# Self-attention scores of a decoder layer: each head's 64 rows in a row tile of their own, four score banks and two transposing banks

## The chip, the cores and the metric

The kernel runs on one core of one Trainium2 chip. The metric is the device time of one execution in microseconds (us). TensorE is called PE here, VectorE DVE, ScalarE ACT, GpSimd POOL and SyncE SP. PEld is the weight loading of TensorE.

## What is computed

A decoder layer: self-attention, cross-attention over 1601 context rows, and a mixture of 64 experts, each followed by a layer norm. The change is in the self-attention, which is, cut down, the following (x is 4 x 256 x 256, 32 query heads of 64 in 8 groups of 4, each group with one key head and one value head):

```
qkv = x @ qkv_w.T + qkv_b                        # 256 -> 3072 columns
q = rope(qkv[..., :2048])  -> (b, t, 8, 4, 64)
k = rope(qkv[..., 2048:2560]) -> (b, t, 8, 64);  v = qkv[..., 2560:] -> (b, t, 8, 64)
logits = einsum('bqhmd,bkhd->bhmqk', q, k) / 8   # masked: causal, window of 128
m = max(logits);  e = exp(logits - m)
w = e / (sum(e) + exp(sink - m))                 # one sink per head
x = layernorm(x + einsum('bhmqk,bkhd->bqhmd', w, v) @ out_w.T + out_b)
```

## The kernel before

`self_attention` loops over the 4 batches, one after the other, and every engine has a program written out by hand; they meet in counting semaphores. The 256 tokens of a batch are two tiles of 128 queries. With the window, tile 0 sees 128 keys and tile 1 sees 256. In a batch, the work goes in three stretches.

Projection: PE makes the 3072 columns in chunks of 512 for each tile (L254), DVE and POOL add the bias and rotate, PE transposes the rotated chunks into one of three banks `turn` (L240), and ACT copies them to `qT` (L500) and `kT` (L504). A 128-row piece of `qT` holds two heads, one in partitions 0 to 63 and the other in 64 to 127. `k_twice` holds each key head twice, so that its transpose has the keys in both halves. `kT` has two column blocks per key head: one with the keys in the upper partitions and zeros in the lower, one the other way round, which DVE zeroes once (L330, L331). So one matmul over 128 rows gives the scores of both heads side by side.

Attention: a loop over the 8 groups. `scores(g)` on PE fills three banks `score`: unit 0 has tile 0 of all four heads (4 x 128 keys), units 1 and 2 tile 1 of two heads each (2 x 256 keys). In each bank a bf16 matmul with the identity first writes the mask (L273), then the fp32 products are added (L277). `maxima(g)` on DVE takes each unit's row maxima (L384), scales them to `negm` (L388) and makes `sink_arg` (L391). `exponentials(g)` on ACT does one Exp per head and tile with its row sum (L521), then the sink's (L526). `denominators(g)` on DVE makes `rden` (L402), POOL multiplies the probabilities by it (L472). `turn_probs(g)` on PE transposes them in three fills of the `turn` banks (L288), `copy_probs(g)` on DVE copies these out (L410), and for every second group `weigh_values` multiplies by the values (L299) into the two `proj` banks, the two groups in column tiles of 64, and ACT copies the result (L533).

The order on each engine is fixed. PE does, in step g, `scores(g+2)`, after every second group `weigh_values`, and `turn_probs(g)`. DVE does `maxima(g)`, `denominators(g-1)`, `copy_probs(g-2)`. I call a round of this loop by the group whose scores and maxima it makes, "step G": PE has `scores(G)` and `turn_probs(G-2)` in it; steps 4 and 6 have `weigh_values` between them. `scores(G)` of a unit waits until the exponentials of the same unit of group G-1 have left the bank (`exp_done`):

```
pe.wait_ge(exp_done, at(b, N_UNITS, max(n - 2, 0)))        # before, n = 3 g + u
```

Output: PE multiplies by the output weights (L320), DVE adds and normalizes (L424 to L436), and the next batch begins.

Cross-attention and the experts follow, from about 450 us on; nothing of them is changed.

Of the kernel before, what the change touches and what calls it, by code (L numbers as in the profile page):

```python
# [78 lines left out]
def self_attention(nc, dram, keep):  # L79
# [3 lines left out]
    N_UNITS = G_UNITS * N_GROUPS  # L83
# [3 lines left out]
    TR_FILLS = T_FILLS + N_UNITS  # L87
# [4 lines left out]
    with ExitStack() as ctx:  # L92
# [32 lines left out]
        kT = sb("kT", [P, N_KV, 2, T])  # L125
# [17 lines left out]
        turn = [psum(f"turn{i}", [P, CHUNK]) for i in range(3)]  # L143
        score = [psum(f"score{i}", [P, CHUNK]) for i in range(G_UNITS)]
# [7 lines left out]
        kT_zeroed = sem("kT_zeroed")  # L152
# [62 lines left out]
        def _(pe):  # L215
            for s in (proj_done, turn_done, score_done, pv_done, out_done):
                pe.sem_inc(s, 1)
            with pe.Fori(0, B) as b:
                def claim_turn(f):

                    if f < 3:
                        pe.wait_ge(probs_copied, at(b, N_UNITS, 0))
                    elif f < T_FILLS + 3:
                        pe.wait_ge(turn_copied, at(b, T_FILLS, f - 2))
                    else:
                        pe.wait_ge(probs_copied, at(b, N_UNITS, f - T_FILLS - 2))

                def turn_qk(i):
# [3 lines left out]
                    for part in range(1 if c < Q_CHUNKS else 2):  # L232
                        f = q * (Q_CHUNKS + 2) + c + part
                        claim_turn(f)
                        for n in range(4):
# [4 lines left out]
                            mm = nc.tensor.transpose(turn[f % 3][:, n * P:(n + 1) * P], piece, keep.ident[:, :])  # L240
# [24 lines left out]
                def scores(g):  # L265

                    for u in range(G_UNITS):
                        n = g * G_UNITS + u
                        pe.wait_ge(exp_done, at(b, N_UNITS, max(n - 2, 0)))
                        heads = range(4) if u == 0 else range(2 * u - 2, 2 * u)  # L270
                        q, w = (0, P) if u == 0 else (1, 2 * P)
                        m = masks_bf[:, 0:P] if u == 0 else masks_bf[:, P:KEYS]
                        nc.tensor.matmul(score[u][:, :], ident_bf[:, :],  # L273
                                         m.unsqueeze(1).broadcast_to([P, len(heads), w]), start=True, stop=False)
                        pairs = range(heads[0] // 2, (heads[-1] + 1) // 2)
                        for e, pair in enumerate(pairs):
                            mm = nc.tensor.matmul(score[u][:, e * 2 * w:(e + 1) * 2 * w],  # L277
                                                  qT[:, g * Q_MULT // 2 + pair, q * P:(q + 1) * P],
                                                  kT[:, g, :, 0:w], start=False, stop=(pair == pairs[-1]))
                        mm.then_inc(score_done, 1)  # L280

                def turn_probs(g):
                    pe.wait_ge(normed, at(b, N_GROUPS, g + 1))
                    for u in range(G_UNITS):
                        f = T_FILLS + g * G_UNITS + u
                        claim_turn(f)
                        for m in range(Q_MULT):
                            mm = nc.tensor.transpose(turn[f % 3][:, m * P:(m + 1) * P],  # L288
                                                     probs[:, g % 3, m, u * P:(u + 1) * P], keep.ident[:, :])
                        mm.then_inc(turn_done, 1)  # L290

                def weigh_values(pair):

                    pe.wait_ge(probs_copied, at(b, N_UNITS, (2 * pair + 2) * G_UNITS))
# [9 lines left out]
                pe.wait_ge(kT_zeroed, 2)  # L304
# [21 lines left out]
        def _(dve):  # L326
# [3 lines left out]
            nc.vector.memset(kT[0:DH, :, 1, :], 0.0).then_inc(kT_zeroed, 1)  # L330
            nc.vector.memset(kT[DH:P, :, 0, :], 0.0).then_inc(kT_zeroed, 1)  # L331
            dve.wait_ge(consts_in, 16 * N_CONSTS)
            with dve.Fori(0, B) as b:
# [45 lines left out]
                def maxima(g):  # L379
                    for u in range(G_UNITS):  # L380
                        n = g * G_UNITS + u
                        dve.wait_ge(score_done, at(b, N_UNITS, n + 1))
                        q, lo, hi = (0, 0, 4) if u == 0 else (1, 2 * u - 2, 2 * u)
                        nc.vector.tensor_reduce(mx[:, g % 3, q, lo:hi],  # L384
                                                score[u][:, :].rearrange("p (h k) -> p h k", h=hi - lo), AX_X, ALU.max)\
# [1540 lines left out]
```

## Time and profile before

| what | before |
|---|---|
| median of three runs | 1402.22 us (1402.14 to 1406.92) |
| the profiled execution: its own time | 1408.18 us |
| its span | 1406.4 us |
| mean granted TensorE clock | 0.944 |
| busy: PE, DVE, ACT, POOL | 1231.0, 956.7, 653.3, 436.2 us |

Busy time is the time in which an engine works on an instruction; the span is the time from the first to the last one. A share of busy time is a mean over stretches with different limits, so the rows below are taken from the attention stretch of the first batch, which the other three repeat (the first `scores` of the third batch stand at 264.75 us, those of the first at 46.99 us, two batches earlier).

### The profile page before, as it was taken

The page shows a single profiled execution, that of the slowest core. Times are in us where ns is not written, and L with a number is a line of the kernel's source. Part 1 is how long each engine was busy: PE and PEld are TensorE (multiplying, and loading weights), DVE is VectorE, ACT ScalarE, POOL GpSimd, SP SyncE. Part 2 cuts the span into 40 slices and gives each one's busy share as a digit, 9 for nine tenths or more (in the row PEclk, how much of TensorE's full clock was granted, in tenths as well). Part 3 has the DMA queues.
Part 4 walks back from the last instruction along what each step waited for, and adds up shares of the span by engine and source line. Part 5 has one row for each costly group of instructions (what it writes and reads, how often), then busy time and mean ns, then how long its engine had stood idle before and what let it go on. Part 6 is the DMA issues. An engine that isn't in the chain of part 4 may idle for free. (4 is left out here: it accounts for less than half of the span.)

```text
span 1406.4 us, 24468 instructions
## 1 busy us (share of the span) xinstructions
PE 1231.0 (88%) x7660; PEld 778.1 (55%) x7660; DVE 956.7 (68%) x1904; ACT 653.3 (46%) x1553; POOL 436.2 (31%) x526
## 2 busy tenths in 40 slices
PE   7889899898897598989799879999897699999996
PEld 3445455455455473456445654466343588888884
DVE  6765774774782487868675968767782567767776
ACT  2541450550460275668366846666565233333331
POOL 4444443452551370025100620044000034343432
PEclk9899899899898699999899999999998699999999
DMA  8000000000000001000100010000000333233320
GB/s 308 16 1 0 15 0 0 15 0 0 0 0 24 20 2 48 2 2 2 49 1 2 2 49 2 1 1 1 1 2 0 107 103 125 105 105 109 121 98 30
DMA packets 19531, 51.65 MB, mean 37 GB/s; under 512 B 3629, under 2 KB 7597, under 8 KB 19311
## 3 DMA queue, kind: packets, MB, share of 16 engines
q1 hardware_dynamic: 15965, 39.49, 8.2%
q10 hardware_dynamic: 3474, 11.00, 2.1%
q8 instruction: 50, 0.82, 0.3%
q14 instruction: 42, 0.34, 0.1%
HBM read 49.16 MB, written 1.32 MB: 36 GB/s over the span
## 5 line engine op out<-in xcount | busy, mean ns | idle before, releaser
L1422 ACT ACTIVATE probs<-xscore 128x512 f32<-128x512 f32 (+1 forms) x416 | 225.2, 593 | 117.9 <-PE xscore L895 115.9
L1145 DVE TENSOR_REDUCE mx_part<-wide 128x1 f32<-128x448 f32 x352 | 198.1, 619 | 22.2 <-PE wide L862 21.3
L1609 PE MATMUL gate_up<-h_parts,w_parts 128*128 128x512 f32 x792 | 195.8, 397 | 3.8 <-DVE w_parts L1659 3.8
L1609 PEld LDWEIGHTS gate_up<-h_parts,w_parts 128*128 128x128 f32 x792 | 151.6, 192 | 38.3 <-issue 4.2
L1766 POOL TENSOR_TENSOR act_w<-prod,mix_w 128x512 f32<-128x512 f32 x66 | 107.3, 1626 | 191.9 <-DVE prod L1718 162.8
L895 PE MATMUL xscore<-qTx,kTx 128*128 128x256 bf16 (+1 forms) x832 | 138.0, 283 | 23.8 <-DVE qTx L1170 13.5
L915 PE MATMUL outs<-probs,v 128*32 128x256 f32 (+2 forms) x1792 | 144.4, 397 | 0.1
L521 ACT ACTIVATE probs<-score,negm 128x128 f32<-128x128 f32 (+1 forms) x256 | 103.7, 427 | 61.8 <-DVE negm L388 61.8
L472 POOL TENSOR_TENSOR probs<-probs,rden 128x512 f32<-128x512 f32 x64 | 92.5, 1466 | 127.8 <-DVE rden L402 127.8
L895 PEld LDWEIGHTS xscore<-qTx,kTx 128*128 128x128 bf16 (+1 forms) x832 | 63.7, 100 | 121.9 <-ACT probs L1422 81.5
L1802 ACT ACTIVATE th<-gate_up 128x512 f32<-128x512 f32 x66 | 39.5, 598 | 173.7 <-PE gate_up L1609 173.7
L862 PE MATMUL wide<-kTx,qT 128*128 128x448 bf16 (+1 forms) x448 | 107.6, 341 | 2.3 <-ACT v L1412 1.9
L1621 PE MATMUL y_sum<-act_parts,w_parts 128*128 128x512 f32 x396 | 104.2, 399 | 5.0 <-ACT act_parts L1814 2.6
L277 PE MATMUL score<-kT,qT 128*128 128x256 f32 (+1 forms) x256 | 106.8, 522 | 0.0
L254 PE MATMUL proj<-w_qkv,xT 128*128 128x512 f32 x192 | 91.8, 612 | 10.5 <-DMA b_qkv<-in_qkv_b 9.0
L457 POOL TENSOR_TENSOR y_sin<-hT,sin 128x256 f32<-128x256 f32 x80 | 91.0, 1159 | 31.7 <-DVE hT L360 31.7
L1715 DVE SCALAR_TENSOR_TENSOR gated<-th,gate_up 128x512 f32<-128x512 f32 x66 | 45.5, 689 | 76.2 <-ACT th L1802 76.1
L384 DVE TENSOR_REDUCE mx<-score 128x2 f32<-128x512 f32 (+1 forms) x96 | 66.1, 688 | 37.2 <-PE score L277 36.4
L1621 PEld LDWEIGHTS y_sum<-act_parts,w_parts 128*128 128x128 f32 x396 | 74.5, 189 | 23.6 <-ACT act_parts L1814 4.5
L762 PE MATMUL wide<-w_kv,ctxT 128*128 128x256 f32 (+1 forms) x272 | 75.0, 402 | 5.9 <-DVEq L1023 5.9
L410 DVE COPY probsT<-turn 128x512 f32<-128x512 f32 x96 | 59.8, 683 | 25.7 <-PE turn L288 25.7
L915 PEld LDWEIGHTS outs<-probs,v 128*32 128x32 f32 (+2 forms) x1792 | 35.4, 108 | 67.2 <-issue 35.2
(179 smaller groups left out, 2030.6 us busy)
## 6 DMA issues: line engine op xcount, KB each, us to landing
mix_w<-mix_rows SPq DMA_DIRECT2D x33, 512.0 KB, 3.9
weights<-in_pairs SPq DMA_DIRECT2D x33, 384.0 KB, 4.1
ctxT<-in_ctxT SPq DMA_DIRECT2D x3, 1601.0 KB, 6.8
w_qkv<-in_qkv_wT ACTq DMA_DIRECT2D x3, 1024.0 KB, 9.9
w_out<-in_out_wT ACTq DMA_DIRECT2D x1, 2048.0 KB, 20.3
ctxT<-in_ctxT ACTq DMA_DIRECT2D x1, 1601.0 KB, 21.9
b_qkv<-in_qkv_b ACTq DMA_DIRECT2D x3, 512.0 KB, 10.9
xT<-in_xT SPq DMA_DIRECT2D x4, 256.0 KB, 2.8
```

The lines of the kernel that those rows point to most:

```text
L254: mm = nc.tensor.matmul(proj[j % 2][:, :], xT[:, k, q * P:(q + 1) * P], w_qkv[:, k, c * CHUNK:(c + 1) * CHUNK], start=(k == 0), stop=(k == ...
L277: mm = nc.tensor.matmul(score[u][:, e * 2 * w:(e + 1) * 2 * w], qT[:, g * Q_MULT // 2 + pair, q * P:(q + 1) * P], kT[:, g, :, 0:w], start= ...
L472: op = nc.gpsimd.tensor_tensor(p, p, rden[:, g % 3, q, :].unsqueeze(2).broadcast_to([P, Q_MULT, hi - lo]), ALU.mult)
L521: op = nc.scalar.activation(probs[:, g % 3, m, q * P:q * P + w], score[u][:, e * w:(e + 1) * w], ACT.Exp, bias=negm[:, g % 3, q, m:m + 1], ...
L862: nc.tensor.matmul(max_bank(g, i)[:, 0:cols], qT0[:, h, q * P:(q + 1) * P], kT[:, h, lo:lo + cols], start=True, stop=True).then_inc(wide_d ...
L895: mm = nc.tensor.matmul(score[pair][0:n, e * T:(e + 1) * T], kT[:, g * GH + j, t * P:t * P + n], qT[:, g % 2, j, :], start=True, stop=True)
L915: mm = nc.tensor.matmul(outs[32 * j:32 * j + V_COLS, side_, :], v1[0:rows, v_tile, g * GH + j, :], probs[0:rows, (slot + j // 2) % 6, j % ...
L1145: nc.vector.tensor_reduce(mx_part[:, q, e, c - 1:c] if c else mx[:, q, e, 0:1], max_bank(g, i)[:, 0:cols], AX_X, ALU.max).then_inc(mx_read ...
L1422: nc.scalar.activation(probs[0:n, m % 6, :, :].rearrange("p e t -> p (e t)"), score[pair][0:n, :], ACT.Exp).then_inc(exp_done, 1)
L1609: mm = nc.tensor.matmul(gate_up[:, c, s, :], w_parts[:, slot, w, lo:lo + P], h_parts[:, h, k, c * HALF:(c + 1) * HALF], start=(i == 0), st ...
L1621: mm = nc.tensor.matmul(y[:, c, d, :], w_parts[:, slot, w, GU + d * P:GU + (d + 1) * P], act_parts[:, c, a, :], start=(first and i == 0), ...
L1766: nc.gpsimd.tensor_tensor(act_w[:, c, :], prod[:, c, :], mix_w[:, slot, c * HALF:(c + 1) * HALF], ALU.mult)\
```

## The change

Each head's product now contracts over its own 64 partitions: `kT` has one block per key head, with the keys in both halves and no zeros, and the matmuls of the two heads of a pair ("side" 0 and 1) read partitions 0 to 63 or 64 to 127 and write to different banks. The four banks of `score` are indexed by tile q and side; of tile 0 each holds 2 x 128 keys, of tile 1 2 x 256. So there are two score units per group in place of three, `turn` has two banks in place of three, and all four mask matmuls of a group stand ahead of its products. The two zeroing instructions are gone, and a key chunk is copied to `kT` by one ACT instruction of 128 partitions in place of two of 64. In the diff's core, lines that only rename counters are left out:

```
@@
-    N_UNITS = G_UNITS * N_GROUPS
+    N_FILLS = G_UNITS * N_GROUPS
+    N_SCORES = QT * N_GROUPS
+    N_TURN = 2
@@
-        kT = sb("kT", [P, N_KV, 2, T])
+        kT = sb("kT", [P, N_KV, T])
@@
-        turn = [psum(f"turn{i}", [P, CHUNK]) for i in range(3)]
-        score = [psum(f"score{i}", [P, CHUNK]) for i in range(G_UNITS)]
+        turn = [psum(f"turn{i}", [P, CHUNK]) for i in range(N_TURN)]
+        score = psum("score", [P, QT, 2, CHUNK])
@@ def claim_turn(f)
-                    if f < 3:
-                        pe.wait_ge(probs_copied, at(b, N_UNITS, 0))
-                    elif f < T_FILLS + 3:
-                        pe.wait_ge(turn_copied, at(b, T_FILLS, f - 2))
+                    if f < N_TURN:
+                        pe.wait_ge(probs_copied, at(b, N_FILLS, 0))
+                    elif f < T_FILLS + N_TURN:
+                        pe.wait_ge(turn_copied, at(b, T_FILLS, f - N_TURN + 1))
                     else:
-                        pe.wait_ge(probs_copied, at(b, N_UNITS, f - T_FILLS - 2))
+                        pe.wait_ge(probs_copied, at(b, N_FILLS, f - T_FILLS - N_TURN + 1))
@@ def scores(g)
-                    for u in range(G_UNITS):
-                        n = g * G_UNITS + u
-                        pe.wait_ge(exp_done, at(b, N_UNITS, max(n - 2, 0)))
-                        heads = range(4) if u == 0 else range(2 * u - 2, 2 * u)
-                        q, w = (0, P) if u == 0 else (1, 2 * P)
-                        m = masks_bf[:, 0:P] if u == 0 else masks_bf[:, P:KEYS]
-                        nc.tensor.matmul(score[u][:, :], ident_bf[:, :],
-                                         m.unsqueeze(1).broadcast_to([P, len(heads), w]), start=True, stop=False)
-                        pairs = range(heads[0] // 2, (heads[-1] + 1) // 2)
-                        for e, pair in enumerate(pairs):
-                            mm = nc.tensor.matmul(score[u][:, e * 2 * w:(e + 1) * 2 * w],
-                                                  qT[:, g * Q_MULT // 2 + pair, q * P:(q + 1) * P],
-                                                  kT[:, g, :, 0:w], start=False, stop=(pair == pairs[-1]))
+                    for q in range(QT):
+                        pe.wait_ge(exp_done, at(b, N_SCORES, max(g * QT + q - 1, 0)))
+                        w = (q + 1) * P
+                        m = masks_bf[:, 0:P] if q == 0 else masks_bf[:, P:KEYS]
+                        for side in range(2):
+                            nc.tensor.matmul(score[:, q, side, 0:2 * w], ident_bf[:, :],
+                                             m.unsqueeze(1).broadcast_to([P, 2, w]), start=True, stop=False)
+                    for q in range(QT):
+                        w = (q + 1) * P
+                        for e in range(2):
+                            for side in range(2):
+                                r = slice(side * DH, (side + 1) * DH)
+                                mm = nc.tensor.matmul(score[:, q, side, e * w:(e + 1) * w],
+                                                      qT[r, g * Q_MULT // 2 + e, q * P:(q + 1) * P],
+                                                      kT[r, g, 0:w], start=False, stop=(e == 1))
                         mm.then_inc(score_done, 1)
@@ def maxima(g)
-                        nc.vector.tensor_reduce(mx[:, g % 3, q, lo:hi],
-                                                score[u][:, :].rearrange("p (h k) -> p h k", h=hi - lo), AX_X, ALU.max)\
+                        nc.vector.tensor_reduce(mx[:, g % 3, q, :].rearrange("p (e s) -> p s e", s=2),
+                                                score[:, q, :, 0:2 * w].rearrange("p s (e k) -> p s e k", e=2), AX_X, ALU.max)\
@@ ACT, key chunks
-                            for s in range(2):
-                                rows, lo = slice(s * DH, (s + 1) * DH), 4 * (c - Q_CHUNKS)
-                                op = nc.scalar.activation(kT[rows, lo:lo + 4, s, q * P:(q + 1) * P], src[rows], ACT.Copy)
+                            lo = 4 * (c - Q_CHUNKS)
+                            op = nc.scalar.activation(kT[:, lo:lo + 4, q * P:(q + 1) * P], src, ACT.Copy)
```

On PE, before, the scores of group 2 stand so in the program (`score<-masks_bf,ident_bf` is a mask, `score<-kT,qT` a product over both heads of a pair, with its moving columns; a bracket names the counters waited for, and REGISTER_ALU rows compute a wait's value):

```order
L273 MATMUL score<-masks_bf,ident_bf 128x512 [waits exp_done]
L277 MATMUL score<-kT,qT 128x256 x2
L269 REGISTER_ALU
L273 MATMUL score<-masks_bf,ident_bf 128x512 [waits exp_done]
L277 MATMUL score<-kT,qT 128x512
L269 REGISTER_ALU
L273 MATMUL score<-masks_bf,ident_bf 128x512 [waits exp_done]
L277 MATMUL score<-kT,qT 128x512
```

A unit's mask waits for its own bank's exponentials, and its products follow at once. After, the same group:

```order
L274 MATMUL score<-masks_bf,ident_bf 128x256 [waits exp_done]
L274 MATMUL score<-masks_bf,ident_bf 128x256
L270 REGISTER_ALU
L274 MATMUL score<-masks_bf,ident_bf 128x512 [waits exp_done]
L274 MATMUL score<-masks_bf,ident_bf 128x512
L281 MATMUL score<-kT,qT 128x128 x4
L281 MATMUL score<-kT,qT 128x256 x4
```

Both masks, with both waits, now stand ahead of the first product; the second wait is for the last exponentials of the group before. There are eight products in place of four, of 128 or 256 columns in place of 256 or 512.

On DVE, before, the maxima of group 0 and the start of those of group 1:

```order
L384 TENSOR_REDUCE mx<-score 128x4 [waits score_done]
L388 TENSOR_SCALAR negm<-mx 128x4 [waits mx_ready]
L382 REGISTER_ALU
L384 TENSOR_REDUCE mx<-score 128x2 [waits score_done]
L388 TENSOR_SCALAR negm<-mx 128x2 [waits mx_ready]
L382 REGISTER_ALU
L384 TENSOR_REDUCE mx<-score 128x2 [waits score_done]
L388 TENSOR_SCALAR negm<-mx 128x2 [waits mx_ready]
L391 TENSOR_TENSOR sink_arg<-negm,sinks 128x8 [waits negm_ready]
L382 REGISTER_ALU
L384 TENSOR_REDUCE mx<-score 128x4 [waits score_done]
```

After:

```order
L384 TENSOR_REDUCE mx<-score 128x2x2 [waits score_done]
L388 TENSOR_SCALAR negm<-mx 128x4 [waits mx_ready]
L383 REGISTER_ALU
L384 TENSOR_REDUCE mx<-score 128x2x2 [waits score_done]
L388 TENSOR_SCALAR negm<-mx 128x4 [waits mx_ready]
L391 TENSOR_TENSOR sink_arg<-negm,sinks 128x8 [waits negm_ready]
L383 REGISTER_ALU
L384 TENSOR_REDUCE mx<-score 128x2x2 [waits score_done]
```

There are two maxima per group; the first has 512 elements per partition as before, the second 1024 from two banks.

## Rows read from the trace of the kernel before

**Rows 1.** The page: busy us of each engine, share of the span, instructions.

```profile
...
PE 1231.0 (88%) x7660; PEld 778.1 (55%) x7660; DVE 956.7 (68%) x1904; ACT 653.3 (46%) x1553; POOL 436.2 (31%) x526
...
```

**Rows 2.** Busy us of each engine in two stretches, and the granted clock.

```profile
core 0: us, PE busy (x) PEld busy (x) DVE busy (x) ACT busy (x) POOL busy (x), PEclk, DMA share, GB/s
...
61.96:66.62 4.66, 4.66 (x26) 3.09 (x24) 4.52 (x10) 2.23 (x14) 2.89 (x2) 1.00 0.01 2
66.62:74.04 7.42, 7.42 (x36) 3.85 (x36) 5.95 (x16) 5.69 (x28) 4.65 (x4) 1.00 0.01 2
...
```

**Rows 3.** Timeline of PE: start, us, what, how often, idle before it.

```profile
...
66.84 1.03 PE L277 MATMUL score<-kT,qT 128*128 128x256 f32 x4
...
67.70 0.38 PE L273 MATMUL score<-masks_bf,ident_bf 128*128 128x512 bf16 x1
...
69.00 1.02 PE L277 MATMUL score<-kT,qT 128*128 128x512 f32 x2
...
69.95 2.79 PE L299 MATMUL proj<-probsT,v 128*64 128x512 f32 x12
...
72.67 1.53 PE L288 MATMUL turn<-ident,probs 128*128 128x128 f32 x12
...
```

**Rows 4.** Groups of instructions by line and shape: busy us, mean ns of one.

```profile
...
L384 DVE TENSOR_REDUCE mx<-score 128x4 f32<-128x512 f32 x32 | 22.0, 688 | 24.6 <-PE score L277 24.1
...
L1145 DVE TENSOR_REDUCE mx_part<-wide 128x1 f32<-128x448 f32 x352 | 198.1, 619 | 22.2 <-PE wide L862 21.3
...
L288 PEld LDWEIGHTS turn<-ident,probs 128*128 128x128 f32 x384 | 42.2, 140 | 25.7 <-POOL probs L472 12.1 <-issue 11.9 <-DVE probsT L410 0.7
...
```

**Rows 5.** Timeline of DVE, ACT and POOL in a step with weigh_values.

```profile
...
69.46 0.58 DVE L388 TENSOR_SCALAR negm<-mx 128x4 f32<-128x4 f32 x1
...
70.21 0.37 ACT L521 ACTIVATE probs<-score,negm 128x128 f32<-128x128 f32 x1 [1.73 <-DVE negm L388]
...
70.67 0.17 DVE L388 TENSOR_SCALAR negm<-mx 128x2 f32<-128x2 f32 x1
...
71.60 0.49 ACT L521 ACTIVATE probs<-score,negm 128x256 f32<-128x256 f32 x1
...
72.28 2.89 POOL L472 TENSOR_TENSOR probs<-probs,rden 128x512 f32<-128x512 f32 x2 [2.27 <-DVE rden L402]
...
73.39 0.24 ACT L526 ACTIVATE sink_exp<-sink_arg 128x8 f32<-128x8 f32 x1
...
73.47 1.89 DVE L410 COPY probsT<-turn 128x512 f32<-128x512 f32 x3 [1.26 <-PE turn L288]
...
```

**Rows 6.** Timeline of the start of the attention stretch.

```profile
...
44.52 2.41 ACT L504 ACTIVATE kT<-turn 64x512 f32<-64x512 f32 x4 [3.90 <-PE turn L240]
...
46.99 0.61 PE L273 MATMUL score<-masks_bf,ident_bf 128*128 128x512 bf16 x1 [1.65 <-ACT kT L504]
...
49.34 0.69 DVE L384 TENSOR_REDUCE mx<-score 128x4 f32<-128x512 f32 x1 [6.03 <-PE score L277]
...
57.70 0.69 DVE L384 TENSOR_REDUCE mx<-score 128x4 f32<-128x512 f32 x1
...
```

**Rows 7.** Windows of the start, of an idle stretch, and of what follows it.

```profile
46.99:52.63 5.64, 5.64 (x11) 3.04 (x12) 1.73 (x4) 1.73 (x9) 0.00 (x0) 0.57 0.01 1
...
90.70:92.76 2.06, 0.00 (x1) 0.01 (x1) 2.06 (x5) 1.06 (x6) 1.83 (x2) 1.00 0.00 0
93.00:96.00 3.00, 3.00 (x8) 0.72 (x7) 1.05 (x2) 0.00 (x0) 2.66 (x3) 0.50 0.00 0
...
```

**Rows 8.** Timeline of the end of the attention stretch.

```profile
...
87.27 0.69 DVE L384 TENSOR_REDUCE mx<-score 128x4 f32<-128x512 f32 x1
...
92.76 4.49 PE L299 MATMUL proj<-probsT,v 128*64 128x512 f32 x12 [2.07 <-DVE probsT L410]
...
101.69 2.80 PE L299 MATMUL proj<-probsT,v 128*64 128x512 f32 x12 [1.14 <-DVE probsT L410]
...
105.77 6.50 PE L320 MATMUL proj<-w_out,oT 128*128 128x256 f32 x29 [1.28 <-ACT oT L533]
...
```

More of the change, by code:

```diff
@@ L239, in turn_qk @@
                                 piece = k_twice[:, q, part * 4 + n, :, :].rearrange("p s d -> p (s d)")
-                            mm = nc.tensor.transpose(turn[f % 3][:, n * P:(n + 1) * P], piece, keep.ident[:, :])
+                            mm = nc.tensor.transpose(turn[f % N_TURN][:, n * P:(n + 1) * P], piece, keep.ident[:, :])
                         mm.then_inc(turn_done, 1)
@@ L292, in weigh_values @@
                 def weigh_values(pair):
-                    pe.wait_ge(probs_copied, at(b, N_UNITS, (2 * pair + 2) * G_UNITS))
+                    pe.wait_ge(probs_copied, at(b, N_FILLS, (2 * pair + 2) * G_UNITS))
                     if pair:
@@ L379, in maxima @@
                 def maxima(g):
[L380 to L383, printed above, removed]
-                        nc.vector.tensor_reduce(mx[:, g % 3, q, lo:hi],
-                                                score[u][:, :].rearrange("p (h k) -> p h k", h=hi - lo), AX_X, ALU.max)\
+                    for q in range(QT):
+                        n, w = g * QT + q, (q + 1) * P
+                        dve.wait_ge(score_done, at(b, N_SCORES, n + 1))
+                        nc.vector.tensor_reduce(mx[:, g % 3, q, :].rearrange("p (e s) -> p s e", s=2),
+                                                score[:, q, :, 0:2 * w].rearrange("p s (e k) -> p s e k", e=2), AX_X, ALU.max)\
                           .then_inc(mx_ready, 1)
-                        dve.wait_ge(mx_ready, at(b, N_UNITS, n + 1))
-                        nc.vector.tensor_scalar(negm[:, g % 3, q, lo:hi], mx[:, g % 3, q, lo:hi], -SM_SCALE, None, ALU.mult)\
+                        dve.wait_ge(mx_ready, at(b, N_SCORES, n + 1))
+                        nc.vector.tensor_scalar(negm[:, g % 3, q, :], mx[:, g % 3, q, :], -SM_SCALE, None, ALU.mult)\
                           .then_inc(negm_ready, 1)
-                    dve.wait_ge(negm_ready, at(b, N_UNITS, (g + 1) * G_UNITS))
+                    dve.wait_ge(negm_ready, at(b, N_SCORES, (g + 1) * QT))
                     nc.vector.tensor_tensor(sink_arg[:, g % 3], negm[:, g % 3],
@@ L497, in _ @@
                         act.wait_ge(turn_done, at(b, TR_FILLS, f + 1))
-                        src = turn[f % 3][:, :].rearrange("p (n t) -> p n t", n=4)
+                        src = turn[f % N_TURN][:, :].rearrange("p (n t) -> p n t", n=4)
                         if c < Q_CHUNKS:
@@ L508, in exponentials @@
                 def exponentials(g):
-                    for u in range(G_UNITS):
-                        n = g * G_UNITS + u
-                        act.wait_ge(negm_ready, at(b, N_UNITS, n + 1))
-                        if u == 0:
+                    for q in range(QT):
+                        n, w = g * QT + q, (q + 1) * P
+                        act.wait_ge(negm_ready, at(b, N_SCORES, n + 1))
+                        if q == 0:
                             if g >= 3:
@@ L516, in exponentials @@
                                 act.wait_ge(den_ready, at(b, N_GROUPS, g - 2))
-                            heads, q, w = range(4), 0, P
-                        else:
-                            heads, q, w = range(2 * u - 2, 2 * u), 1, 2 * P
-                        for e, m in enumerate(heads):
-                            op = nc.scalar.activation(probs[:, g % 3, m, q * P:q * P + w], score[u][:, e * w:(e + 1) * w],
+                        for m in range(Q_MULT):
+                            e, side = m // 2, m % 2
+                            op = nc.scalar.activation(probs[:, g % 3, m, q * P:q * P + w], score[:, q, side, e * w:(e + 1) * w],
                                                       ACT.Exp, bias=negm[:, g % 3, q, m:m + 1], scale=SM_SCALE,
```

11 lines of the change are left out of this document (4 added, 7 removed).

## The prediction

> **What bounds the kernel now.** The change lies in the attention stretch, so I read the page first and then that stretch. The page has PE busy for 1231.0 us of the span, more than any other engine [rows 1], but that is a mean over three stages. The table by windows cuts out one step without and one with `weigh_values`: PE is busy for all of the 4.66 us and all of the 7.42 us [rows 2], so in the middle of the attention PE sets the pace, at 12.08 us for two groups. DVE is not far behind: 4.52 + 5.95 = 10.47 us in the same two stretches [rows 2]. ACT has 2.23 + 5.69 = 7.92 us. So PE can give at most 1.6 us per two groups before DVE's work alone is longer.
>
> The PE rows give its prices. Four fp32 passes of 256 columns take 67.70 - 66.84 = 0.86 us, 0.215 each (an fp32 product counts as two instructions, or passes); a pass of 512 takes 0.43. From 67.70 to 69.00 lie two masks and two passes of 512, so a mask of 512 takes (1.30 - 0.86) / 2 = 0.22 us. The twelve passes of `weigh_values` start at 69.95, and the transposes behind them at 72.67 [rows 3]. Twelve times 0.43 would be 5.16 us and they took 2.72, so two column tiles of 64 do work at once. Going over to them cost 69.95 - (69.00 + 0.86) = 0.09 us and coming back 2.72 - 6 x 0.43 = 0.14 us.
>
> **What the change takes off PE.** Per group, masks are 1536 columns before and after, 0.66 us. The products stream 2 x 256 + 2 x 512 = 1536 columns in two passes before, 2.58 us; after, 4 x 128 + 4 x 256 = 1536 again. The columns do not get fewer; only if the two row tiles work side by side does the time halve, to 0.43 for tile 0 and 0.86 for tile 1. No row has a row tile. The nearest is the column tile, which ran two at a time, and I take that; both ends of the range for the products are 1.29 us (side by side) and 2.58 us (not). A middle value: the weight loads of the transposes are busy 42.2 us for 384, 0.11 each [rows 4]; after, there are 16 loads per group instead of 8, and if they go one by one while the products of a pair would need one pass of 0.11 us per two loads, tile 0 takes 8 x 0.11 = 0.88 us in place of 0.43.
>
> The Trainium skill, "TensorEngine Tiling (Array Packing)", section "Key Properties", says that different tiles load weights and multiply in parallel, and that changing the tiling mode drains TensorE; by that rule the products are 1.29 us, and not 1.72. The column tiles' rows agree with both halves of it. The same page's "PSUM Bottleneck" speaks against the change: tiling makes TensorE faster and not what empties PSUM. By it the 1.6 us that DVE leaves would be a ceiling.
>
> **What it makes serial.** This is the term that decides. Before, a unit's mask and products waited for the same unit's exponentials, so while ACT worked on units 1 and 2, PE wrote unit 0 of the next group. After, both masks stand ahead of the first product, and the second mask waits for the last exponential of the group before. PE is in order, so the products of tile 0, and behind them DVE's first maximum, start only when ACT has finished the whole group before. The loop is closed: maximum, exponentials, mask, product, maximum. I count one round from the start of DVE's first maximum in a step (0):
>
> - first maximum 0.69 (the 512-element row [rows 4]), `negm` 0.04 later for 0.17, ACT 0.17 behind it (70.21 after 69.46 + 0.58) [rows 5]: exponentials from 1.07;
> - four of 128 columns: 71.60 - 70.21 = 1.39, to 2.46. The second maximum has 1024 elements. The slope from 448 to 512 elements is (688 - 619) / 64 = 1.08 ns [rows 4], so 1.24 us; it ends at 2.2, with `negm` and ACT's 0.17 at 2.55;
> - four of 256 columns: 73.39 - 71.60 = 1.79, and 0.14 until the last row sum is read: 4.5;
> - the two masks of tile 1, 0.44: 4.95 (those of tile 0 went earlier); change of mode 0.1, products of tile 0 0.43: 5.5; 0.2 until DVE has them: **5.7 us**.
>
> A step without `weigh_values` thus cannot be shorter than 5.7 us. PE's other work fits in it, with a hole: `turn_probs` makes two fills by about 1.7, and the third must wait for the first copy, since there are two banks now. The copies stand behind `rden` on DVE. In the trace POOL starts 72.28 - 70.67 = 1.61 us after the second `negm`, with the third maximum (0.69) and its small instructions between [rows 5]; without that maximum it is 0.8 us after a maximum's end, so `rden` is at 3.0, the first copy at 3.65, the third fill from 3.75 to 4.2. PE is idle from 1.7 to 3.75.
>
> A step with `weigh_values` is set by PE: products of tile 1 end at 0.65, then 0.1 + 2.58 + 0.14 to 3.47, two fills to 4.37, the first copy from 4.15 to 4.8 (1.89 for three [rows 5]), the third fill 4.9 to 5.35, masks 0.66, mode 0.1, products 0.43, 0.2 to DVE: **6.8 us**. Here the third `turn` bank would have saved 0.5.
>
> So two groups take 12.5 us in place of 12.08, although PE has 2.6 us less to do.
>
> **The start.** Four copies to `kT` take 2.41 us ahead of the first mask [rows 6]; two of 128 partitions take 1.2: gain 1.2 us. But at that point PE runs at the lower clock, 1.2 GHz: the window from 46.99 to 52.63 has 0.57 [rows 7]. Before, PE was then busy without a gap and the clock rose in the first group. After, PE stands from the end of `scores(0)` until the exponentials of group 0 are done, some 3.5 us, and again in group 1, since no transposes are due yet. I take these two rounds at 1.2 GHz: the tile 1 products take 1.7 us and delay the second maximum by 0.8, masks and products of the next tile 0 take 0.87 more: 5.7 + 0.8 + 0.87 = 7.4 us each. First maximum: before 2.35 us after the first mask (49.34 - 46.99) [rows 6], after 2.6, but 1.2 earlier: at 48.4.
>
> Steps 0 to 6 then take 7.4 + 7.4 + 5.7 + 5.7 + 6.8 + 5.7 + 6.8 = 45.5 us; before, DVE's first maximum of group 7 came at 87.27 [rows 8], 37.9 after 49.34. That is +7.6, with the start -0.9.
>
> **The clock in the middle.** PE's idle stretch before `weigh_values` at 92.76 is 2.07 us; behind it the granted clock was 0.50, and `weigh_values` took 4.49 in place of 2.79 us [rows 7, 8]. The other three batches show the same. Gaps of 1.14 and 1.28 us [rows 8] were not followed by a fall. The new gap, 1.7 to 3.75, is as long as the one that was. Where the clock falls, the third fill, the masks of tile 1 and the products of tile 0 take twice as long: +1.4 us. Half of the three such steps: +2.1 us per batch (ends 0 and 4.2).
>
> **The end.** From group 7's first maximum to the output matmuls it was 105.77 - 87.27 = 18.5 us [rows 8]. After, PE makes a fill until 4.2 and can begin `weigh_values` at 5.1, so it may keep its clock; then POOL's last multiplication (done at 9.4) is next, and the whole is 2.7 us shorter; if the clock has fallen, nothing is won. Half: -1.3. Two `turn` banks cost 0.2 there, the two zeroings stand ahead of DVE's first work, which waits for constants anyway, and in the projection a chunk's four passes of 512 (1.7 us) lie between two fills, while a copy takes 0.6, so two banks do.
>
> **The sum.** Per batch -0.9 + 7.6 + 2.1 - 1.3 = +7.5 us, four batches **+30 us**. On the profiled execution (1408.18 us, span 1406.4) that gives 1438; that execution is 6 us above the median, so I put it on the median: 1402.2 + 30 = 1432.
>
> **The rivals.**
> - *Weight loads one by one, or the clock falling in nearly every round* (14 in 100). For it: 16 loads per group at 0.11 us. Tile 0 costs 0.45 more in five warm rounds and 0.9 in two cold ones, +4 per batch; with a fall in all three steps and no gain at the end +3.4 more: +15, so 1402 + 60 = 1462 at the worst, 1448 with either one.
> - *The row tiles do not overlap* (10 in 100), that is, the change does not do what it says. Against it: the column tiles [rows 3]. Tile 1's products end 0.85 later and tile 0's 0.43: 6.8 and 8.0 us for the two kinds of step, 9.9 for the cold ones; 56 us in place of 45.5, +18 per batch, 1474, less where the busier PE keeps its clock: 1460.
> - *The clock stays up* (10 in 100), also in the first two rounds. Seven steps take 5 x 5.7 + 2 x 6.8 = 42.1, +4.2; start -1.4, end -2.7: 0 per batch, 1402, and up to 1410 if only the middle is warm.
> - *PE's saved time is passed on* (6 in 100), on the other side. If I am wrong that the loop is closed, two groups fall to DVE's 10.5 us, 1.6 less: over three pairs and four batches -19, with the `kT` copies (-5) 1378. It decides from a round of 5.2 us downward; my round needs 3.3 us of exponentials alone and 1.5 of maxima and waits, so only a hidden overlap of mask and exponentials would do it.
>
> **How the numbers follow.** Forecast 60 in 100, 1432, by itself 1416 to 1448. A measurement of this kernel tells about 0.5% from no change, 7 us: 1395 to 1409 is the same. Slower 0.60 + 0.14 + 0.10 + 0.02 of the warm case = 0.86, same 0.08, faster 0.06. The range for 8 in 10 goes from 1407, leaving out the faster case and the better half of the warm one, to 1458, leaving out the upper ends of the two slow ones.
>
> **What would show it.** In the new trace: the products with two starts at a time, a group in 1.3 us (else the overlap is wrong); DVE's first maxima 5.7 and 6.8 us apart in the middle of the stretch and 7.4 at its start; PE's idle time ahead of the mask of tile 1, released by ACT's exponentials, as a new entry in its waits, some 4 us in each of the first two rounds; the third fill waiting for DVE's copy; a granted clock below 0.944. It would be wrong if the masks of tile 1 did not wait, that is, if `exp_done` came before PE gets there.

## The result, and the profile after

The changed kernel takes 1433.49 us (median of four, 1432.65 to 1435.14) against 1402.18 us (1399.76 to 1406.92): ratio 1.0221, 95% interval 1.0192 to 1.0249. It is slower by 31 us, the prediction was 1432. Its profiled execution took 1435.14 us, with a span of 1433.3 us and a granted clock of 0.931.

The self-attention holds all of it, and nearly all of that is its attention stretch. Counted from the span's start, the output matmuls of the fourth batch began at 433.03 us before and at 464.01 us after, 31.0 later. What follows, which is unchanged, took 973.4 us before and 969.3 after in the two profiled executions, so their spans differ by only 26.9 us; the medians are 31.3 us apart. The busy times on the page, which answer to [rows 1]:

```profile
PE 1218.4 (85%) x7948; PEld 772.9 (54%) x7948; DVE 939.0 (66%) x1838; ACT 644.2 (45%) x1537; POOL 436.4 (30%) x526
```

PE did 12.6 us less and DVE 17.7 us less than before. PE, DVE and ACT have less to do and POOL has the same, and the kernel is slower: the time went into waits. The timeline of PE in the first batch (start, us, what, how often, idle before it) answers to [rows 3, 6]:

```profile
47.56 1.46 PE L274 MATMUL score<-masks_bf,ident_bf 128*128 128x256 bf16 x4 [0.76 <-ACT kT L503]
...
52.71 0.39 PE L274 MATMUL score<-masks_bf,ident_bf 128*128 128x256 bf16 x2 [1.26 <-ACT probs L518]
54.95 1.03 PE L274 MATMUL score<-masks_bf,ident_bf 128*128 128x512 bf16 x2 [1.85 <-ACT probs L518]
...
59.69 0.61 PE L274 MATMUL score<-masks_bf,ident_bf 128*128 128x256 bf16 x2 [0.83 <-ACT probs L518]
62.35 1.03 PE L274 MATMUL score<-masks_bf,ident_bf 128*128 128x512 bf16 x2 [2.05 <-ACT probs L518]
...
71.80 1.09 PE L292 MATMUL turn<-ident,probs 128*128 128x128 f32 x8
74.52 0.66 PE L292 MATMUL turn<-ident,probs 128*128 128x128 f32 x4 [1.63 <-DVE probsT L410]
75.01 1.09 PE L274 MATMUL score<-masks_bf,ident_bf 128*128 128x256 bf16 x4
76.03 1.58 PE L281 MATMUL score<-kT,qT 64*128 64x128 f32 x16
77.54 2.80 PE L303 MATMUL proj<-probsT,v 128*64 128x512 f32 x12
80.27 1.09 PE L292 MATMUL turn<-ident,probs 128*128 128x128 f32 x8
81.81 0.66 PE L292 MATMUL turn<-ident,probs 128*128 128x128 f32 x4 [0.44 <-DVE probsT L410]
```

In the first two rounds PE stands until ACT's exponentials (L518) let the masks go, those of tile 0 (1.26 and 0.83 us) and then those of tile 1 (1.85 and 2.05 us); in the middle it stands for 1.63 us ahead of the third fill, until DVE's first copy (L410) frees one of two banks. Sixteen passes of products take 77.54 - 76.03 = 1.51 us with the change of mode, where they took 2.58 + 0.1. DVE's first maxima of the same batch, first two, then those of groups 3 to 5 and the last:

```profile
50.22 0.69 DVE L384 TENSOR_REDUCE mx<-score 128x4 f32<-128x512 f32 x1 [5.45 <-PE score L281]
57.20 0.69 DVE L384 TENSOR_REDUCE mx<-score 128x4 f32<-128x512 f32 x1 [4.06 <-PE score L281]
...
71.05 0.69 DVE L384 TENSOR_REDUCE mx<-score 128x4 f32<-128x512 f32 x1 [0.76 <-PE score L281]
...
76.79 0.69 DVE L384 TENSOR_REDUCE mx<-score 128x4 f32<-128x512 f32 x1 [0.89 <-PE score L281]
...
83.80 0.69 DVE L384 TENSOR_REDUCE mx<-score 128x4 f32<-128x512 f32 x1 [0.61 <-PE score L281]
...
98.18 0.69 DVE L384 TENSOR_REDUCE mx<-score 128x4 f32<-128x512 f32 x1 [0.61 <-PE score L281]
```

Before, a batch went from the first to the last of these in 37.9 us [rows 6, 8]. Over the four batches the mean was 38.18 and is now 46.90. Windows of the same stretch (us; busy of PE, PEld, DVE, ACT, POOL; granted clock; DMA), which answer to [rows 7]:

```profile
54.00:56.00 2.00, 1.04 (x4) 0.21 (x4) 0.00 (x0) 1.00 (x5) 0.00 (x0) 0.57 0.00 0
56.00:58.00 2.00, 2.00 (x14) 1.83 (x16) 0.77 (x2) 0.00 (x0) 0.00 (x0) 0.50 0.00 0
...
66.00:68.00 2.00, 2.00 (x10) 1.57 (x8) 1.64 (x4) 1.26 (x7) 0.00 (x0) 0.51 0.00 0
68.00:70.00 2.00, 1.21 (x9) 0.70 (x8) 1.81 (x5) 1.79 (x9) 1.66 (x2) 1.00 0.01 4
```

The clock is at its lower level, 1.2 GHz, from about 55 to 68 us, into the third round. In the second batch it was there through all three rounds: the windows from 162 to 184 us have 0.50. In the kernel before it was back at 2.4 GHz by about 52 us, in the first round, and stayed there until 92 us.

### The profile page after: what moved, and what is told of

The parts are those of the page before. It is cut to its first block and busy times, and to the rows that moved or that the text cites. A ratio compares the mean times of both kernels' runs of the same rounds, so it can differ in the third digit from the quotient of the medians.

```text
span 1433.3 us, 24926 instructions
## 1 busy us (share of the span) xinstructions
PE 1218.4 (85%) x7948; PEld 772.9 (54%) x7948; DVE 939.0 (66%) x1838; ACT 644.2 (45%) x1537; POOL 436.4 (30%) x526
## 5 line engine op out<-in xcount | busy, mean ns | idle before, releaser
L518 ACT ACTIVATE probs<-score,negm 128x128 f32<-128x128 f32 (+1 forms) x256 | 103.9, 426 | 97.8 <-DVE negm L388 97.7
L384 DVE TENSOR_REDUCE mx<-score 128x4 f32<-128x512 f32 x64 | 61.3, 958 | 77.1 <-PE score L281 77.1
L292 PE MATMUL turn<-ident,probs 128*128 128x128 f32 x384 | 58.7, 290 | 30.4 <-DVE probsT L410 30.4
L410 DVE COPY probsT<-turn 128x512 f32<-128x512 f32 x96 | 62.8, 685 | 30.6 <-PE turn L292 29.7
L292 PEld LDWEIGHTS turn<-ident,probs 128*128 128x128 f32 x384 | 42.9, 146 | 56.1 <-DVE probsT L410 39.5
```

The source lines that it names most:

```text
L292: mm = nc.tensor.transpose(turn[f % N_TURN][:, m * P:(m + 1) * P], probs[:, g % 3, m, u * P:(u + 1) * P], keep.ident[:, :])
L518: op = nc.scalar.activation(probs[:, g % 3, m, q * P:q * P + w], score[:, q, side, e * w:(e + 1) * w], ACT.Exp, bias=negm[:, g % 3, q, m:m ...
```

## The experiments

All kernels are measured by the same yardstick: us between DVE's first maxima of neighbouring groups in the third batch, the mean over four batches from the first to the last, and the time. The ratios are to executions of the kernel before that were made alongside each kernel; their medians lie between 1402.18 and 1406.04 us. In the second batch of e5 the clock fell twice in the middle of the stretch (steps of 6.27, 7.53, 6.42 and 7.38 us), which is in its mean.

| kernel | steps, third batch | mean of batch | median us | ratio (95%) |
|---|---|---|---|---|
| before | 4.91 3.78 5.90 5.15 6.58 5.39 6.56 | 38.18 | 1402.18 | 1 |
| changed | 6.77 7.40 6.46 5.74 7.01 5.74 7.02 | 46.90 | 1433.49 | 1.0221 (1.0192 to 1.0249) |
| e1 masks by tile | 4.58 5.69 10.0 6.32 7.31 5.85 7.31 | 46.38 | 1426.2 | 1.0155 (1.0110 to 1.0200) |
| e2 before, two turn banks | 4.47 3.79 6.61 5.99 8.08 6.11 8.07 | 43.21 | 1422.68 | 1.0148 (1.0101 to 1.0195) |
| e3 before, masks first | 5.61 6.62 5.75 5.92 7.41 5.74 7.42 | 43.99 | 1426.87 | 1.0165 (1.0123 to 1.0208) |
| e4 sides apart | 7.13 7.55 6.60 5.76 7.11 5.76 7.11 | 47.43 | 1435.21 | 1.0217 (1.0170 to 1.0264) |
| e5 values between fills | 7.26 7.05 6.45 5.74 6.50 5.74 6.50 | 46.21 | 1435.25 | 1.0217 (1.0181 to 1.0253) |
| e6 busy start | 5.85 5.62 5.61 5.74 7.01 6.55 7.82 | 43.98 | 1419.75 | 1.0116 (1.0081 to 1.0151) |
| e7 both rounds open | 4.67 5.36 8.56 5.16 6.47 5.60 6.38 | 42.65 | 1423.75 | 1.0144 (1.0115 to 1.0173) |
| e8 open and busy | 5.43 5.17 6.39 5.16 6.47 5.60 6.37 | 40.63 | 1410.64 | 1.0050 (1.0030 to 1.0071) |
| e9 same, end repaired | 6.56 4.30 6.38 5.17 6.48 5.60 6.37 | 40.85 | 1407.46 | 1.0028 (1.0009 to 1.0047) |
| e10 before, busy | 3.78 3.78 5.84 5.16 6.57 5.39 6.56 | 37.08 | 1388.49 | 0.9887 (0.9862 to 0.9912) |
| e11 e9, all busy | 4.30 5.17 6.38 5.17 6.46 5.61 6.37 | 39.46 | 1403.64 | 0.9998 (0.9979 to 1.0017) |
| e12 one row tile | 9.94 9.94 10.17 6.91 8.31 8.52 11.57 | 68.40 | 1523.64 | 1.0833 (1.0803 to 1.0862) |

**e1**, the changed kernel with the products inside the loop over tiles:

```
                         for side in range(2):
                             nc.tensor.matmul(score[:, q, side, 0:2 * w], ident_bf[:, :], ...)
-                    for q in range(QT):
-                        w = (q + 1) * P
                         for e in range(2):
```

> The changed kernel, but in each group the masks and products of tile 0 stand ahead of the masks and products of tile 1, so that only tile 1 waits for the last exponentials of the group before. Theory 1 (the closed round of maximum, exponentials, mask and product is the loss): the round of tile 1 is then 5.2 us (masks 0.44, mode 0.1, products 0.86, 0.2, maximum 1.24, 0.38, exponentials 1.93), a step without weigh_values falls from 5.75 to about 5.2, one with it from 7.0 to about 6.6, and the first two from 7.4 to about 5.8; the seven steps of a batch take 40.4 us in place of 46.9, the kernel 1408 us (1402 to 1418). Theory 2 (two turn banks and the changes of tiling mode are the loss): nothing is won, two more changes of mode per group cost 0.2 us, 1433 to 1440 us.

It came to 1426.2, far from 1408 and above the expected range. In the third batch the first two rounds shrank to 4.58 and 5.69 us, but the third grew to 10.0 (8.8 in the first two batches), so the three together took 20.3 us in place of 20.6. The third is where the first transposes of probabilities join PE's work, and from 284 to 296 us the windows have a clock of 0.50. In the middle the steps without `weigh_values` did not fall (5.8 to 5.9 where the clock was up), and those with it grew from 7.0 to 7.3. PE's rows show the wait behind the steps in the middle:

```profile
427.11 1.09 PE L290 MATMUL turn<-ident,probs 128*128 128x128 f32 x8
429.90 0.66 PE L290 MATMUL turn<-ident,probs 128*128 128x128 f32 x4 [1.70 <-DVE probsT L408]
430.39 0.38 PE L274 MATMUL score<-masks_bf,ident_bf 128*128 128x256 bf16 x2
430.71 0.71 PE L279 MATMUL score<-kT,qT 64*128 64x128 f32 x8
```

The scores follow the third fill at once, and that one waits for DVE's first copy. DVE does the copy behind both maxima and the reciprocal, and its next maximum needs those scores:

```profile
425.62 0.69 DVE L382 TENSOR_REDUCE mx<-score 128x4 f32<-128x512 f32 x1 [0.18 <-PE score L279]
...
429.15 1.29 DVE L408 COPY probsT<-turn 128x512 f32<-128x512 f32 x2
...
431.47 0.69 DVE L382 TENSOR_REDUCE mx<-score 128x4 f32<-128x512 f32 x1 [0.18 <-PE score L279]
```

That is a second closed round: maxima, reciprocal, copy, third fill, scores, maxima. It takes 431.47 - 425.62 = 5.85 us, about as long as the one over the mask.

**e2**, the kernel before with `turn` of two banks, and `claim_turn` counting by two.

> The kernel before with two transposing banks in place of three, and nothing else. Theory 1 (the closed round is the loss, the banks cost some): the third fill of a group waits for DVE's first copy, which stands behind the reciprocal; here PE has no other slack, so a step without weigh_values grows from 5.2 to about 6 us and one with it by 0.6, some 5 us per batch, 1423 us (1410 to 1430). Theory 2 (the banks are the loss of the whole change): 1430 us or more. If the banks cost nothing: 1402.

1422.68 us: the second round alone costs the kernel before 5 us per batch (43.21 - 38.18). Steps without `weigh_values` came to 6.0 and 6.1 as expected; those with it grew by 1.5 us, not by 0.6, and the end of the stretch was 0.9 shorter (17.6 against 18.5).

**e3**, the kernel before with all three masks of a group ahead of its products, each mask with its old wait.

> The kernel before with its three masks of a group ahead of its products, each mask with its old wait; three transposing banks, zero-padded keys. Theory 1: the round closes here too (exponentials done 4.5 us after the first maximum, mask 0.22, products of unit 0 0.86, 0.2): steps without weigh_values 5.8 us, with it 7.4, the first two 6.5 to 8 with the clock down; +7.5 us per batch, 1432 us (1420 to 1442), about what the whole change costs. Theory 2 (banks, modes): 1402 us, since PE has the same work in another order.

1426.87 us, 5 below the expected middle, and steps of 5.74 and 7.41, within 0.1 us of the 5.8 and 7.4 worked out from the rows. With three turn banks and no row tile, the order of the masks alone costs 5.8 us per batch.

**e4**, the changed kernel with `for side` outside `for e`.

> The changed kernel, but the products of a tile go side by side in time no more: both pairs of side 0 first, then both of side 1, so that two row tiles are at work together only where one side follows the other. If the row tiles overlap in the changed kernel (theory 1): products take about 2.2 us per group in place of 1.5, tile 0 comes 0.3 us later and tile 1 0.6 later, with the clock down twice that: +1 us per warm step, +2 per cold one, some +9 per batch, 1468 us (1450 to 1485). If the overlap does not come from the order, or there is none: 1433 us.

1435.21 us: 33 us less than by theory 1, and what the expectation gives for an overlap that does not come from the order. The sixteen passes took 1.61 us in place of 1.51. This row is cut off by its window, 0.13 us behind the first start of the products, and has two passes already; the second row is of e12, in which all products are in one row tile, cut off at the same place, and has one:

```profile
428.87 0.39 PE L281 MATMUL score<-kT,qT 64*128 64x128 f32 x2
...
102.91 0.37 PE L281 MATMUL score<-kT,qT 64*128 64x128 f32 x1
```

**e12** asks whether two row tiles are at work at all. It is the changed kernel with `r = slice(0, DH)` for both sides; it leaves out the scores of every second head, which gets its neighbour's.

> The changed kernel with all products on rows 0 to 63: side 1 reads the partitions of side 0, so that every second head gets its neighbour's scores and the output is another one; shapes, banks, number and order of the products are the same. If the halved time of the products comes from two row tiles at work at once, it is gone here: sixteen passes take 2.6 us in place of 1.5, steps without weigh_values 6.4 to 6.8 us, with it 8.0, the kernel 1465 us (1455 to 1485). If the two passes of one fp32 product overlap in a single half-height tile, nothing changes: 1433 us.

First its products in a step at the upper clock, and then one at the lower; in the changed kernel the former row has 1.58:

```profile
102.91 2.88 PE L281 MATMUL score<-kT,qT 64*128 64x128 f32 x16
...
109.82 5.26 PE L281 MATMUL score<-kT,qT 64*128 64x128 f32 x16
```

So the halved time comes from two different row tiles (e12), and the order in which the program names them hardly matters (e4). "TensorEngine Tiling (Array Packing)" of the Trainium skill says in "Key Properties" that different tiles load and multiply in parallel; the pair of runs agrees (1.51 us for the sixteen passes in two tiles, 2.8 in one). At the upper clock the steps took 6.91 and 8.31 us, a little above what was expected. That e12 took 1523.64 us and not 1465 is mostly the clock: in the first batch the windows from 46 to 98 us have 0.50, through the first four steps and into the fifth, and those four took 9.94, 9.94, 10.46 and 10.46 us.

**e5**, the changed kernel with three slots for `probsT` and the value product between the second and the third fill.

> The changed kernel with a third slot for the transposed probabilities in SBUF, and on PE the value product of a pair between the second and the third fill of turn_probs, so that DVE's first copy lies behind it. Masks still ahead of all products. Theory 1 (two closed rounds of about equal length: the one over the masks, and one over the two turn banks, in which DVE's reciprocal and first copy free the third fill, behind which the next scores stand): a step with weigh_values falls from 7.0 to 6.45 us, one without stays at 5.75, since the mask round holds it; with 0.5 at the end -1.6 us per batch, 1427 us (1422 to 1431). Theory 2 (the turn banks alone are the loss): both kinds of step fall and the kernel comes to 1415 us or less.

Steps with `weigh_values` fell from 7.01 to 6.50 and those without stayed at 5.74, as expected. That they stayed doesn't tell the two rounds apart, though: with no value product between the fills, the third one waits for the first copy there as before, so this edit leaves both rounds closed in them. And the kernel did not gain: 1435.25 us is outside the expected range, because of the end of the stretch:

```profile
453.31 1.96 PE L293 MATMUL turn<-ident,probs 128*128 128x128 f32 x8 [1.71 <-POOL probs L474]
455.20 4.85 PE L304 MATMUL proj<-probsT,v 128*64 128x512 f32 x12
```

In group 6, the value product now stands behind fills that wait for POOL, and runs at the lower clock. From the last first maximum to the output matmuls it was 467.54 - (401.67 + 45.71) = 20.2 us in the fourth batch, against 18.2 in the changed kernel (19.4 against 17.9 in the mean of the four).

**e6**, the changed kernel with this after `scores(0)` and after `scores(1)`:

```
+ pe.wait_ge(y_ready, at(b, N_PROJ, N_PROJ))
+ for _ in range(8):
+     nc.tensor.matmul(proj[0][:, :], ident_bf[:, :],
+                      masks_bf[:, 0:P].unsqueeze(1).broadcast_to([P, 4, P]), start=True, stop=True)
```

> The changed kernel with eight bf16 products of 512 columns into an unused bank after the scores of group 0 and again after those of group 1; their result is thrown away. They fill PE's idle time in the first two rounds. Theory of the clock (the first two rounds are 7.4 us and the third 6.5 because PE's granted clock is at its lower level, 1.2 GHz, when it has nothing to do): the clock rises in the first round and stays, rounds of about 6.9, 5.8 and 5.8, some -2.8 us per batch, 1422 us (1416 to 1428), though PE does more. Rival (the rounds are long for another reason): 1433 us or more, the extra work added.

1419.75 us. Work that nobody needs makes the kernel 14 us faster: the first three rounds take 5.85, 5.62 and 5.61 in place of 6.77, 7.40 and 6.46. In the first batch the windows from 52 to 84 us have a granted clock of 1.00, where the changed kernel had 0.50 from 56 to 68. In three of the four batches it fell later on, and the last two steps took 14.3 to 14.4 us in place of 12.8.

**e7**, masks by tile as in e1, slots and value product as in e5, and in steps without `weigh_values` tile 0's scores of the next group ahead of the third fill:

```
+                    if g + 2 < N_GROUPS:
+                        score_tile(g + 2, 1)
+                    turn_probs(g, (0, 1))
+                    if weigh:
+                        weigh_values(g // 2 - 1)
+                        turn_probs(g, (2,))
+                    if g + 3 < N_GROUPS:
+                        score_tile(g + 3, 0)
+                    if not weigh:
+                        turn_probs(g, (2,))
```

> The changed kernel with both rounds opened: masks and products of tile 0 ahead of the masks of tile 1, tile 0's scores of the next group ahead of the third fill in steps without weigh_values, three slots for transposed probabilities and the value product between the fills. Theory 1: steps without weigh_values fall from 5.75 to about 5.2 (DVE's own work and tile 1's round), with it from 7.0 to 6.4, the first three rounds together from 21 to 19; some -5 us per batch, 1412 us (1402 to 1420), where opening the mask round alone left them at 5.8. If only one of the two rounds counted, the kernel would come out at the 1426 us of the kernel with masks by tile.

1423.75 us, above the expected range, since the third round still took 8.6 and the end still had e5's fault. In the middle, the steps without `weigh_values` took 5.8 with only the mask's round opened (e1), and take 5.16 and 5.60 with both opened. What sets the 5.60 of the later of them stays open.

**e8** is e7 with e6's spare products.

> Both rounds opened as in the kernel ahead of this one, and the eight spare products after the scores of groups 0 and 1 that keep PE busy. Theory: the gains add up, the first three rounds come to about 16.5 us, 1402 us (1394 to 1410), that is, what the kernel before takes. If the clock does not matter: 1412 us or more.

1410.64 us, just above the expected range; the first three rounds take 17.0 us in place of 18.6.

**e9** is e8 with the value product of group 6's step ahead of its fills.

> Both rounds opened and PE kept busy in the first two, as in the kernel of 1410.6 us, but in the step of group 6, where no scores are left to be made, the value product of the pair before stands ahead of turn_probs again, as in the changed kernel. Theory: the end of the stretch grew by 2 us per batch because the first two fills there wait for POOL's multiplication and the value product waited behind them; with it in front the end is back at 16.7 to 18.3 us, -1.7 us per batch, 1404 us (1399 to 1409). Rival (the end is set by the last group's own chain): no change, 1410.

1407.46 us, inside its range but above 1404; its interval (1.0009 to 1.0047) is just above no difference. In the profiled executions the end of the stretch fell from 20.2 to 17.5 us per batch, into the range expected for it, but the medians are only 3.2 us apart; the profile of e8 is of one of its slowest executions (1414.3) and that of e9 of one of its fastest (1404.2).

**e10** goes back to the kernel before and adds only spare products, 14 and 8 around the last key transposes and 9 ahead of the third pair's value product.

> The kernel before with spare bf16 products of 512 columns on PE into the unused bank proj0, results thrown away: 14 while it waits for the key chunk, 8 behind the key transposes, 9 ahead of the value product of the third pair. Row tiles, score banks and turn banks as before. Theory of the clock: the first scores and that value product run at 2.4 GHz in place of 1.2: about -2 us at the start and -1.3 at the end of each batch's attention, 1404 - 13 = 1391 us (1385 to 1397). Rival (those stretches are set by DVE, ACT and POOL, so PE's clock there costs nothing): 1404.

1388.49 us, the fastest kernel here:

```profile
151.13 0.39 PE L283 MATMUL score<-masks_bf,ident_bf 128*128 128x512 bf16 x1 [0.34 <-ACT kT L517]
...
192.75 2.10 PE L222 MATMUL proj<-masks_bf,ident_bf 128*128 128x512 bf16 x9
194.98 2.80 PE L309 MATMUL proj<-probsT,v 128*64 128x512 f32 x12
```

The value product behind the nine spare ones takes 2.80 us in place of 4.49 [rows 8], and the first mask's row is 0.39 us in place of 0.61 [rows 6]. In the first batch every window from 40 to 104 us has a granted clock of 1.00; in the kernel before those from 42 to 50 and the one from 94 to 96 have 0.50.

**e11** is e9 with the spare products around the key transposes too.

> The first kernel of this call with the 14 and 8 spare products around the key transposes as well. Theory of the clock: key transposes, first masks and products at 2.4 GHz, -1.7 us per batch against that kernel, 1397 us (1391 to 1402), that is, row tiles with both rounds opened and the clock held, level with or a little behind the kernel before with the clock held.

1403.64 us, above the expected range. The seven steps fell by 1.4 us against e9, but the end of the stretch took 19.2 us in three of four batches in place of 17.5: behind the last idle stretch the clock fell (in the second batch 0.69 and 0.50 in the windows from 200 to 204 us). Over the seven steps the clock was held up in both e11 and e10, and there they compare the two orders: 39.46 against 37.08 us per batch.

## Why the prediction was right, and where a step of it was not

- *The closed round over the mask.* 5.7 us worked out for a step without `weigh_values`, 5.74 measured; e3 shows the same round in the kernel before. The mechanism holds.
- *The step with `weigh_values`.* 6.8 worked out, 7.01 measured; tile 0's products took 0.1 longer than the 0.43 taken. e5 shows that the wait for the first copy is 0.5 of it, the figure given for a third bank.
- *The third fill "fits in".* This step failed. I held that of the two rounds only the mask's binds in a step without `weigh_values`. e1 opened it and the step stayed at 5.8: the round over the two turn banks is about equally long. Each alone is enough for the loss in those steps: the banks' in e1 (5.8), the mask's in e3 (5.74, with three banks). The forecast of the time did not suffer, as both rounds stand in the changed kernel together.
- *The row tiles overlap.* Right (e12). The middle case, loads one by one with 0.88 us for tile 0, is out: tile 0's part took 0.55, as the sixteen passes need 1.51 in all.
- *The start.* 7.4 each for the first two rounds; 7.13 and 7.39 in the mean of the four batches. PE's idle time ahead of the masks was put at some 4 us in each; it was 1.26 + 1.85 = 3.1 and 0.83 + 2.05 = 2.9, part of it ahead of tile 0's masks. The third I took at 5.7 plus its share of a falling clock, and it was 6.46 in every batch, since the clock came back only in it. e6, in which the clock was back up by 52 us and the three rounds took 5.6 to 6.5 us, shows that the clock is the cause of all three.
- *The clock in the middle.* I had half of three steps per batch falling, +2.1 us. It fell in one batch of four (6.55 and 7.83 in the first one), +1.6 us there, +0.4 in the mean. Too large, and it made up for the third round.
- *Seven steps together.* +7.6 and +2.1 predicted, +8.7 measured (46.90 - 38.18).
- *The end and the beginning.* -1.3 predicted for the end. It took 16.8, 18.3, 18.5 and 18.2 us against 18.5: -0.55 in the mean, as the clock fell ahead of that value product in three of four batches. From the last key transposes to the first maximum it was 5.39 us in three batches and 4.57 in one, in place of 5.97: -0.8 in the mean against -0.9.
- *Two banks in the projection.* I held that "two banks do" there. They did not in the first batch. ACT's first copy out of a `turn` bank starts only at about 24 us, behind a wait for a constant's DMA, as before; with two banks PE's third fill has to wait for it:

```profile
24.62 0.63 PE L242 MATMUL turn<-ident,roped 128*128 128x128 f32 x4 [1.69 <-ACT qT L500]
```

  The kernel before has this fill at 23.12 us, without a wait, and e2, which is that kernel with two banks, waits here too (1.13 us). So the last key transposes of the first batch start at 44.83 in place of 43.37 us, 1.5 later; the term was put at nothing.
- *The sum.* (8.7 - 0.55 - 0.8) x 4 + 1.5 = 30.9 of the 31.0 us. That 1432 was hit so closely is in part luck. Per batch the loss to the clock in the middle was put 1.7 us too high and the gain at the end 0.75 too high; the rounds themselves came out at +8.3 in place of +7.6, most of it in the third; and the 1.5 us of the projection were not in the sum at all.

Where the expected gain went: PE's product time fell as the change says, but in this stretch PE was only just the bound. Its saved time turned into waits in two rounds. In the first rounds the clock then fell again or did not rise, which took more of the saving back.

## What to carry to other kernels

When work is regrouped (masks together, banks by tile), write down for each wait what must be finished before it, and follow the chain round until it meets itself; the length of that closed chain is a floor for the loop, whatever any engine saves. Look for a second one before opening the first: here two were about equally long, and opening one of them (e1) gave nothing in the steps without the value product. Count banks in every stretch that uses them: two were too few in the projection as well, once, where the engine that empties them started late. Banks are not free to move: the one taken from the transposes cost about 20 us in the kernel before (e2).

## What the runs showed of the hardware that was not expected

- Spare products paid. Thirty-one bf16 products per batch whose result is thrown away made the kernel before 1.13% faster (0.9862 to 0.9912), by keeping PE at 2.4 GHz ahead of work on the path. In e6 eight after each of two groups were worth 14 us.
- Passes of two row tiles overlapped although the program names four passes of one tile first: 1.61 us for the sixteen (e4) against 1.51 with the tiles in turn and 2.8 in one tile (e12). Whether PE starts them out of the program's order, or gets there by another means, the records don't tell; that stays open.
- An idle stretch of the same length is not always followed by a fall: 1.63 and 1.70 us passed without one in the first batch of the changed kernel, and another of 1.70 was followed by 0.61 in a window of 2 us behind it. Even the 3.38 us ahead of the last key transposes passed in the third batch (1.00 from 276 to 278 us, 0.89 from 278 to 280), where the first batch shows 0.52 and 0.50 behind them.
